# Where VectorE loads the base positions of the count stage: four at once, or one per group

**Profile.** The page is one execution under the profiler, slowest core; times in us unless marked ns, Lnnn a source line. Parts: engine busy times, 40 slices in busy tenths (PEclk is TensorE's granted clock), DMA queues, the critical chain, the costliest instruction groups (busy, mean ns, idle before and its releaser), DMA issues.

```text
span 1837.6 us, 39441 instructions
## 1 busy us (share of the span) xinstructions
PE 1384.3 (75%) x12560; PEld 1032.1 (56%) x12560; DVE 907.2 (49%) x2977; ACT 767.9 (42%) x1237; POOL 751.0 (41%) x676
## 2 busy tenths in 40 slices
PE   5888888699437777777777777777777777777795
PEld 4333333498326565556555556665666655666685
DVE  7888888656423343334333434433343433334364
ACT  6766666403313333333333333333333333333352
POOL 3000000004654555555555555555555555455520
PEclk9999999799658878787878787777777777877797
DMA  2000000100211111000110001110001100101000
GB/s 64 2 2 2 2 2 2 16 14 15 55 33 27 27 26 26 25 25 25 25 25 25 25 25 25 25 25 25 25 25 25 25 25 25 25 25 26 14 4 18
DMA packets 39776, 40.75 MB, mean 22 GB/s; under 512 B 25323, under 2 KB 25932, under 8 KB 39657
## 3 DMA queue, kind: packets, MB, share of 16 engines
q0 software_dynamic: 18432, 18.91, 5.0%
q1 hardware_dynamic: 18007, 20.33, 4.0%
q10 hardware_dynamic: 3282, 0.82, 0.3%
HBM read 36.94 MB, written 2.39 MB: 21 GB/s over the span
## 4 chain that ended last, share of the span: by engine, by line
PE 57%; issue 24%; DVE 8%; DVEq 5%; ACT 3%; POOL 1%; DMA 1%; another core or an unknown queue 0%; ACTq 0%; SPq 0%; POOLq 0%
PE ps L897 22%; PE ps L905 17%; PE ps L883 12%; DVE u L1025 4%; DVE adj L1035 2%; DVEq L1029 2%; PE ps L829 2%; ACT adj L626 2%; DVEq L1025 1%; PE ps L895 1%; PE ps L806 1%; PE ps L717 1%; DVEq L1032 1%; POOL prop L420 1%; DMA xs<-in_x 1%
## 5 line engine op out<-in xcount | busy, mean ns | idle before, releaser
L438 POOL DMA_INDIRECT adj<-x_rows,idx x576 | 708.0, 1229 | 583.0 <-ACT idx L600 423.4
L1273 DVE TENSOR_SCALAR adj<-adj,u 125x1024 f16<-125x1024 f16 x580 | 262.8, 489 | 786.2 <-remote 365.3
L897 PE MATMUL ps<-u,adj 125*128 125x128 f16 x5800 | 431.8, 234 | 142.3 <-issue 141.3
L897 PEld LDWEIGHTS ps<-u,adj 125*128 125x128 f16 x5800 | 381.8, 106 | 197.7 <-issue 185.4
L905 PE MATMUL ps<-adj,u 128*64 128x126 f32 (+1 forms) x1856 | 321.3, 321 | 154.9 <-issue 152.0
L607 ACT COPY adj<-ps 128x576 f32<-128x576 f32 x202 | 129.7, 642 | 632.8 <-PE ps L883 591.5
L905 PEld LDWEIGHTS ps<-adj,u 128*64 128x64 f32 x1856 | 257.4, 165 | 216.1 <-issue 211.6
L883 PE MATMUL ps<-adj 128*128 128x288 f16 x1616 | 256.2, 308 | 52.8 <-issue 34.5
L1263 DVE TENSOR_SCALAR adj<-u,key 128x576 f16<-128x576 f16 x808 | 238.8, 366 | 2.4 <-DVE adj L1253 0.8
L883 PEld LDWEIGHTS ps<-adj 128*128 128x128 f16 x1616 | 157.2, 103 | 126.4 <-issue 58.1
L754 PE MATMUL ps<-u 128*128 128x450 f16 x808 | 188.7, 355 | 50.8 <-ACT u L491 42.8
(11 more groups left out here) (172 smaller groups left out, 623.7 us busy)
## 6 DMA issues: line engine op xcount, KB each, us to landing
adj<-in_src SPq DMA_DIRECT2D x29, 448.0 KB
adj<-x_rows,idx POOLq DMA_INDIRECT x576
u<-lo_terms SPq DMA_DIRECT2D x202, 3.0 KB
adj<-in_src SPq DMA_DIRECT2D x29, 52.0 KB
lo_terms<-u SPq DMA_DIRECT2D x2, 384.0 KB
xs<-in_x ACTq DMA_DIRECT2D x1, 700.0 KB
x_rows<-u SPq DMA_DIRECT2D x25, 28.0 KB
u<-u SPq DMA_DIRECT2D x1, 512.0 KB, 4.2
```

The source lines that it names most:

```text
L438: pool.indirect_dma_start(got16[:, s, j, :], None, x1_rows, bass.IndirectOffsetOnAxis(ap=idx[:, s, j:j + 1], axis=0)).then_inc(MSG.got[s], 16)
L897: last = pe.matmul(ps[:, 5 + c // J, c % J * P:(c % J + 1) * P], masks[0:LO, (z * HI + h) % RING, c * P:(c + 1) * P], split1[0:LO, h, :], ...
L1273: dve.tensor_scalar(masks[0:LO, (z * HI + h) % RING, :], picks16[0:LO, z, :], nodes_at[0:LO, h:h + 1], None, ALU.is_equal).then_inc(MSG.dv ...
```

**Old kernel.**

| what | value |
|---|---|
| median of 3 runs | 1860.99 us (1843.21 to 1861.09) |
| the profiled execution's own time | 1839.42 us |
| its span | 1837.6 us |
| PE busy | 1384.3 us (75%) |
| VectorE (DVE) busy | 907.2 us (49%) |
| ScalarE (ACT) busy | 767.9 us (42%) |
| key one-hots, L1025, 808 operations | 215.4 us busy |
| additions to `adj`, L1035, 202 operations | VectorE idle before them for "issue": 32.3 us, 47 times |

**Task.**

```python
norm = deg_inv_sqrt[row] * deg_inv_sqrt[col]
h = x
for _ in range(K_HOPS):
    h = jax.ops.segment_sum(norm[:, None] * h[row], col, num_segments=n)
out = jax.nn.relu(h @ W.T + b)
...
x = _layernorm(x + _L0_gnn_ref(x, W, b, edge_index), axis=-1)
x = _layernorm(x + _L1_gnn_ref(x, edge_index, edge_type_32, ...), axis=-1)
```

**Modification.** In the loop over rounds the base position of each group is loaded by itself, between the group's key one-hots and its addition; before, the positions of all four groups of a round were loaded together in the first group. The six unrolled groups are as they were.

```diff
                     for s in range(4):
                         g = i * 4 + s
                         one_hots(g + AHEAD, (s + AHEAD) % 4)
-                        if s == 0:
-                            base = bases_of(g, 4)
-                        add_window(g, s % 4, v * NG + g + 1, base[s])
+                        base, = bases_of(g, 1)
+                        add_window(g, s % 4, v * NG + g + 1, base)
```

**Effect.** New time over old: 1.0136, so slower.

| | before | after |
|---|---|---|
| median of 10 runs each | 1848.34 us (1838.7 to 1861.09) | 1876.31 us (1866.26 to 1881.82) |
| ratio to before, 95% interval | | 1.0136 (1.0101 to 1.017) |
| span of the profiled execution | 1837.6 us | 1868.5 us |
| `deg` is set, right behind the last pass over the counts | 347.6 us | 378.2 us |

The change costs 28 us in the medians. In the two profiled executions the span grows by 30.9 us, and 30.6 us of that are there when the count stage ends; what follows takes as long as before.

A forecast was written before the change was run, and what follows sets the result against it. VectorE's sequencer was to become the limit: 0.57 + 0.64 + 0.37 = 1.58 us a group, some 0.1 for addresses, plus the loop's return, taken as 6.75 us a round against 6.03; 35 us in 49 rounds, 1895 us, range 1866 to 1910.

The forecast's parts named there:

- Step 1: Count stage: VectorE sets the pace at 1.35 us an addition; its 0.66 to 0.68 us idle per round is the four-position load.
- Step 2: Rounds of the count stage: single loads would not hide behind the one-hots; the sequencer needs 1.58 us a group against VectorE's 1.35.
- Step 3: Size of the loss in the count stage: 6.75 us a round against 6.03, 0.72 us in 49 rounds, 35 us.
- the load's address: Sequencer, each group of a round: computing the address of each single load adds some 0.1 us to 1.58 us.
- the loop's return: Sequencer, end of each round: the return adds an estimated 0.1 to 0.2 us to 6.3 to 6.7 us.
- the path that sets the end: Count stage: all 35 us of the loss would reach the kernel's end, since everything later waits for the counts.
- The stated way to end on the other side: Count stage: short loads run under the one-hots, round four times 1.35 us, 0.63 us gained in 49 rounds, 1830 us; faster by over 1%: 0.12.

**Why the prediction was right in direction and off in some terms.**

The main cause of the 28 us: in the changed kernel VectorE's sequencer, which computes addresses, loads positions and prepares waits one after the other, needs more time for a group (1.53 to 1.58 us, and 1.94 where the loop returns) than VectorE needs for its work (1.29 us, measured without loads). Its records follow each other without a wait through the whole round of 6.60 us. Before, with one load in a round, the round took 5.98 us: 0.62 us less, 30.4 us in 49 rounds. Taking a fifth off VectorE's one-hots (0.84 us instead of 1.06 for four) left the round of four groups at 6.60 us; taking the loads out brought it to 5.16 us; moving each load ahead of the one-hots left it at 6.57 us. Two loads of two positions in a round, in place of four loads of one, brought it to 6.29 us. The sum of the sequencer sets the pace.

Step 1, that the idle 0.66 to 0.68 us of each round in the kernel before was the load of four positions, held: without loads VectorE hardly idled. The 1.35 us that this step gave VectorE for a group came from one gap of the trace; in the mean it is 1.30 us, which changes nothing in the sum.

Step 2, that single loads would not hide behind the one-hots, held, and it decides the sign. A single load and its preparation take 0.69 to 0.72 us of the sequencer; the load of four took 1.61 with its preparation (from its address step at 327.54 us to 329.15 us in the kernel before). Four single ones are 2.84 us, 1.23 us more in each round.

Step 3, the size, forecast 6.75 us a round and got 6.60, with errors in both directions. The group was put at 1.58 us plus 0.1 for the load's address; it took 1.55. Most of that excess is the step ahead of the waits: 0.13 us in the rows it was taken from, 0.05 us in most groups after. The term that was too small is the loop's return, put at 0.1 to 0.2 us: the group that holds it took 1.94 us, 0.39 more than the others, of which 0.08 are again a longer step ahead of the waits. That these errors partly cancel is luck.

Not all of the 1.23 us shows in the time, because the sequencer of the kernel before also waited. By the program an addition waits in the sequencer until the addition before it has ended. Chain, line and timeline of the kernel before, each in its own view:

```profile
332.15 0.04 DVEq L1033
```

```profile
L1035 DVEq FUSED_REGOPS  x1: 53/53/53, 332.6 to 332.6; - x1
```

```profile
332.20 0.38 DVE L1035 TENSOR_TENSOR adj<-adj,kept 128x450 f16 x1
```

The wait of line 1033 was prepared by 332.19 us, and the address of the addition behind it (line 1035) came at 332.62, when the addition of 332.20 us had ended (332.58); without a wait 0.05 us lie between the two. So this sequencer had some 0.5 us a round in hand, in this round in two such waits (0.16 and 0.38 us), but it couldn't bank them: being ahead ended at the addition before. The account of this round is then 6.03 + 1.23 for the loads - 0.13 for two steps ahead of the waits that are short in the changed kernel - 0.54 for waits that went = 6.59 us, and 6.60 were measured.

Over the whole kernel the forecast was 35 us slower; the trace shows 30.9 and the medians 28. That all of it would be on the path that sets the end held: 30.6 of the 30.9 us are there when the counts end. The absolute time was forecast at 1895 us, within 1866 to 1910, and came at 1876.31. Most of that gap is the start: the forecast was added to 1861 us, the median of three runs, and ten runs of the same kernel have 1848.34. The stated way to end on the other side, 1830 us with every load hidden under the one-hots, would have needed a sequencer that gets ahead in the loop, and no loop with single loads had one. The unrolled groups behind the loop show what that takes: their one-hots need no computed addresses, and the changed kernel does them at 1.29 and 1.31 us with a load each (additions at 371.32, 372.61 and 373.92 us).

The Trainium skill, Perfetto Trace Analysis, section Identifying the Most-Contended Engine, takes VectorE's busy share to find the bottleneck, and as a fair measure of how close it is to its roofline. In this trace the share still picks out VectorE in the steady part (86%, TensorE 76%), but it doesn't show what limits it: it fell, from 230.12 of 260 us to 240.53 of 280 us (89% to 86%), while the round grew from 5.98 to 6.60 us, as the register operations that set the pace are not counted as busy.

**What to carry to other kernels.**

Count what an engine's sequencer does per group (addresses, loads into registers, waits, the loop's branch) like any other engine's work: where its sum exceeded the engine's own here, moving a load gained next to nothing (6.57 us a round against 6.60), splitting loads lost, and a shorter vector operation gained nothing. A gap in one place of a loop may be cheaper than the same work spread out: here one load of four cost about 1.6 us of sequencer time, four loads 2.8. Where a row names a releaser, compare the buffers and the ends: one that in some rounds ends after the instruction has started, and that writes a buffer which the instruction doesn't read, as the copy into `kept` here, only ends at the same time.

**What the runs showed of the hardware that was not expected.**

A load of positions from SBUF into VectorE's registers took 0.30 us for one, 0.53 for two, about 0.75 for three and 0.97 for four, but 0.34 to 0.38 us for four at an index divisible by four (0.58 for the first such load of the second layer). After it, each position needs about 0.28 us more before it can be used as an address.

Between the recorded steps of the sequencer lie 0.03 to 0.075 us that no row lists, and 0.13 us behind the loop's branch; over a round of the changed kernel's 6.60 us they add up to some 2.6 us. The Trainium skill, Perfetto Trace Analysis, section Sequencer-only Instruction (DRAIN, etc), says that the profiler records only the execution of such an instruction and leaves out its wait and its semaphore's way. The trace agrees for the wait: in the kernel before, the wait for the addition of 332.20 us is a stretch of 0.43 us without a record (332.19 to 332.62 us).
